# Bilinear field products: the second half of x's first tile on ScalarE's DMA queue, the first weights on SyncE's

## What was changed

The two loads change places: the second half of tile 0 is issued first on ScalarE's queue, and the first weights are issued second on SP's queue. Each keeps its semaphore, and nothing else differs.

```diff
             @block.sync
             def _(sp):
                 sp.dma_start(x_sb[:, 0:HEAD], x_rows[:, 0:HEAD]).then_inc(x_head_loaded, 16)
-                sp.dma_start(x_sb[:, HEAD:ROW], x_rows[:, HEAD:ROW]).then_inc(x_tile_loaded, 16)
+                sp.dma_start(w_first_fields, w_rows[:, 0:HEAD_FIELDS, :]).then_inc(w_first_loaded, 16)
                 for t in range(1, TILES):
...
             @block.scalar
             def _(act):
-                act.dma_start(w_first_fields, w_rows[:, 0:HEAD_FIELDS, :]).then_inc(w_first_loaded, 16)
+                act.dma_start(x_sb[:, HEAD:ROW], x_rows[:, HEAD:ROW]).then_inc(x_tile_loaded, 16)
```

## The computation

```python
# inputs (512, 50, 32) f32, bilinear_kernel (50, 32, 32) f32
x = jnp.reshape(inputs, (-1, 50, 32))
proj = jnp.einsum('bfe,feg->bfg', x, bilinear_kernel)
out = proj[:, :, None, :] * x[:, None, :, :]
return out.reshape(512, 50 * 50, 32)        # 163.84 MB
```

## The kernel as it stood

| what | value |
|---|---|
| time, median of 3 runs (lowest to highest) | 393.68 us (393.67 to 394.22) |
| the profiled execution: its own time, its span | 393.61 us, 391.8 us |
| VectorE busy | 328.1 us (84%) |
| TensorE matmul, GpSimd, ScalarE busy | 53.7, 26.2, 17.1 us |
| DMA: bytes, mean rate over the span | 167.36 MB, 427 GB/s |
| HBM read, written | 3.48 MB, 163.84 MB |
| DMA from 30 to 380 us | share 1.00, 434 GB/s |
| first weights (32 KB), issue to landing | 3.7 us |
| halves of tile 0 (400 KB each), median issue to landing | 3.8 us |

### One profiled run, no edit

The page is one execution under the profiler, slowest core; times in us unless marked ns, Lnnn a source line. Parts: engine busy times, 40 slices in busy tenths (PEclk is TensorE's granted clock), DMA queues, the critical chain, the costliest instruction groups (busy, mean ns, idle before and its releaser), DMA issues.

```text
span 391.8 us, 708 instructions
## 1 busy us (share of the span) xinstructions
PE 53.7 (14%) x174; PEld 35.2 (9%) x174; DVE 328.1 (84%) x67; ACT 17.1 (4%) x60; POOL 26.2 (7%) x14
## 2 busy tenths in 40 slices
PE   5512121221111200111012112021121000000000
PEld 4401010110100100110001001010010000000000
DVE  3999999999999998898989889898988989893000
ACT  2300000000000000000000000000000000000000
POOL 1896000000000000000000000000000000000000
DMA  8999999999989989899898999999999999999996
GB/s 311 410 429 429 450 418 450 470 406 441 470 376 466 460 388 465 388 465 459 388 465 389 465 453 394 465 459 394 459 394 459 459 394 459 394 459 459 394 465 273
DMA packets 6147, 167.36 MB, mean 427 GB/s; under 512 B 2176, under 2 KB 2176, under 8 KB 2816
## 3 DMA queue, kind: packets, MB, share of 16 engines
q1 hardware_dynamic: 5872, 167.29, 99.1%
q10 hardware_dynamic: 272, 0.03, 0.1%
HBM read 3.48 MB, written 163.84 MB: 427 GB/s over the span
## 4 chain that ended last, share of the span: by engine, by line
DMA 47%; DVE 29%; issue 11%; POOL 2%; PE 2%; ACT 0%; SPq 0%; DVEq 0%; POOLq 0%
DMA out_dram<-ring 46%; DVE ring L167 29%; POOL ring L141 2%; PE proj_ps L240 1%; DMA x_sb<-in_r_inputs_dram 1%; PE xT_ps L221 1%; PE xT_ps L224 0%; ACT proj_sb L197 0%; SPq L120 0%; DVEq L162 0%; POOLq L140 0%; SPq L122 0%
## 5 line engine op out<-in xcount | busy, mean ns | idle before, releaser
L167 DVE TENSOR_TENSOR ring<-x_sb,proj_ps 128x6400 f32<-128x6400 f32 (+3 forms) x66 | 327.4, 5023 | 28.0 <-DMA out_dram<-ring 22.7
L246 PE MATMUL proj_ps<-w_sb,xT 128*128 128x128 f32 (+1 forms) x100 | 37.3, 477 | 257.2 <-DVE ring L167 256.1
L246 PEld LDWEIGHTS proj_ps<-w_sb,xT 128*128 128x128 f32 (+1 forms) x100 | 25.2, 313 | 273.8 <-issue 271.1
L141 POOL TENSOR_TENSOR ring<-x_sb,proj_sb 128x1600 f32<-128x1600 f32 x7 | 24.8, 3577 | 8.9 <-ACT proj_sb L197 8.9
L189 ACT COPY xT<-xT_ps 128x128 f32<-128x128 f32 (+1 forms) x50 | 13.2, 265 | 277.2 <-PE xT_ps L224 277.2
L224 PE MATMUL xT_ps<-ident,x_sb 128*128 128x128 f32 (+1 forms) x50 | 21.3, 427 | 0.0
L224 PEld LDWEIGHTS xT_ps<-ident,x_sb 128*128 128x128 f32 (+1 forms) x50 | 11.1, 221 | 0.5
L240 PE MATMUL proj_ps<-w_first,xT_first 32*128 32x32 f32 x16 | 4.0, 400 | 0.0
L240 PEld LDWEIGHTS proj_ps<-w_first,xT_first 32*128 32x128 f32 x16 | 3.6, 320 | 1.0 <-issue 1.0
L221 PE MATMUL xT_ps<-ident,x_sb 128*32 128x128 f32 x8 | 2.0, 410 | 4.4 <-DMA x_sb<-in_r_inputs_dram 4.4
L150 DVE MEMSET w_sb<- 128x800 f32 x1 | 0.7, 725 | 1.0 <-PEq L276 1.0
(11 more groups left out here) (1 smaller groups left out, 0.1 us busy)
## 6 DMA issues: line engine op xcount, KB each, us to landing
out_dram<-ring SPq DMA_DIRECT2D x19, 7200.0 KB, 35.5
out_dram<-ring SPq DMA_DIRECT2D x1, 6400.0 KB, 22.3
out_dram<-ring SPq DMA_DIRECT2D x1, 5600.0 KB, 15.8
out_dram<-ring SPq DMA_DIRECT2D x3, 1600.0 KB, 5.6
out_dram<-ring SPq DMA_DIRECT2D x1, 4000.0 KB, 12.4
x_sb<-in_r_inputs_dram SPq DMA_DIRECT2D x3, 800.0 KB, 7.1
out_dram<-ring SPq DMA_DIRECT2D x1, 2400.0 KB, 7.1
x_sb<-in_r_inputs_dram SPq DMA_DIRECT2D x2, 400.0 KB, 3.8
```

Of the source, the lines that this page charges most:

```text
L141: nc.gpsimd.tensor_tensor(out=ring[:, f * ROW:(f + 1) * ROW].rearrange("p (j e) -> p j e", e=E), in0=x_sb[:, 0:ROW].rearrange("p (j e) -> ...
L167: nc.vector.tensor_tensor(out=ring[:, slot * ROW:(slot + fields) * ROW].rearrange("p (i j e) -> p i j e", i=fields, e=E), in0=x_sb[:, x_co ...
L246: last = nc.tensor.matmul(proj_ps[:, bank:bank + rows], xT[0:rows, (n % 2) * P:(n % 2 + 1) * P], w_sb[0:rows, f * E:f * E + rows], start=T ...
```

## Measured

About level: a run takes 0.19% more time than it did.

| what | before | after |
|---|---|---|
| time, median of 9 runs each (lowest to highest) | 393.71 us (393.52 to 394.68) | 394.60 us (394.40 to 394.77) |
| ratio after to before, 95% interval | | 1.0019 (1.0011 to 1.0028) |
| profiled execution: its own time, its span | 393.61, 391.8 us | 394.75, 392.9 us |
| first half of tile 0, issue to landing | 3.51 us | 4.43 us |
| first store issued | 10.65 us | 11.72 us |

What follows compares the result with a forecast made beforehand. The prediction took the DMA engines to bound the kernel, its end set by when the first store's data can begin. It summed 393.7 us plus 0.4 us of unhidden slip to 394.1 us, range 393.4 to 394.9.

Steps and rivals of the forecast that it cites:

- Sharing: Start of loads: first half of x, sharing evenly with another 0.41 MB at 442 GB/s, lands up to 0.93 us later.
- The weights: PE's second batch of transposes waits for weights behind the first half; first product and store slip 0.5 to 1.1 us.
- The second half itself: VectorE's first product waits for PE's projections until 6.31 us, so an earlier second half of x buys nothing.
- how much hides: First store's data begins right behind the loads, near 11.5 us; some slip hides there, 0.4 us of 0.8 reaches the end.
- the strongest way to the other side: First store's begin set wholly by its issue, weights cost PE more: 1.2 us slip, nothing hidden, 394.9 us; no own chance.
- its three cases: Whole kernel time: faster by over 0.2%, chance 0.08; within 0.2%, 0.63; slower by over 0.2%, 0.29.

## Review

### Why the prediction was right in direction and range, and which step failed

**What bounds the kernel, and the main cause.** The prediction said that the DMA engines bound the kernel and that time which they lose at the start is not given back. That held. The change makes the kernel 0.89 us slower (393.71 to 394.60 us) because the first half of x, which TensorE waits for, now starts together with 400 KB more on the other queue and lands 0.92 us later (4.43 us after its issue instead of 3.51). The first store is issued 1.07 us later, and the DMA engines, which run out of loads near 11.5 us, leave 1.12 us of their time between 11 and 13 us unused. Two runs show that the late first store is enough to explain the time: with all loads as before and TensorE merely given four needless transposes, the store came 0.72 us late and the kernel took 0.75 us more; with the first weights put behind the second half, the store came 4.93 us late and the kernel took 4.81 us more.

**Sharing.** The prediction took the first half to land up to 0.93 us later, 0.41 MB at 442 GB/s, if the two loads share evenly. TensorE began 0.92 us later. When only 200 KB were put on the other queue, it began 0.34 us later; when the second half stood behind the weights there, and so did not start together with the first, 0.16 us later (4.54 us). The packet records of the changed kernel show the even shares: from 3 to 4 us, 65 packets of the first half start and 68 of the second, all of 3,200 bytes. The Trainium skill, "DMA: Bandwidth & Descriptors", section "Queues, rings and completion order", says that each DMA engine takes turns between the queues for which it has work; the trace of the changed kernel agrees, with these shares and with a second half that lands 4.7 us after its issue beside a first half at 4.4.

**The weights.** The prediction let the first weights, now behind the first half, hold TensorE's second batch of transposes and called the whole slip 0.5 to 1.1 us, taking 0.8. They held it for 0.14 us net, and the slip was 1.07 us, the top of that range. That the weights are not the main cause shows in two runs: moved alone, they left TensorE's begin (4.23 us) and the store's issue (10.50 us) no later than before; with them taken off SyncE's queue again and the second half still first on ScalarE's, TensorE began at 5.28 us all the same. Moved alone they did cost 0.64 us, by another way: the DMA engines ran at 262 to 289 GB/s from 3 to 6 us, and the loads ended late. After the whole change these microseconds ran at 404 to 426 GB/s and the loads ended on time, so that cost is not part of the 0.89 us.

**The second half itself.** The prediction said that an earlier second half buys nothing, since VectorE's first product waits for TensorE's projections. After the change the first product does still wait for the projections, until 7.38 us. But the second half was not earlier: sharing with the first, it landed 5.4 us into the execution (4.7 us after its issue at 0.73), against 5.3 before (4.1 after 1.17), so what an earlier one would buy was not tested. And there was little to spare the other way: when the second half stood behind the weights on the other queue, it landed so late that the first product waited for it until 7.73 us, and the kernel took 0.68 us more.

**The step that failed: how much hides.** The prediction saw 0.85 us between the first store's issue and its first data, found the last loads just ahead of it, and concluded that the store stood behind the loads, so that half of a 0.8 us slip would hide. It does not hide. After the change the loads are through by 11.5 us, yet the store, issued at 11.72 us, sends its first packet 0.87 us later, the same as before. With the first weights put behind the second half, the DMA engines were idle from 11.6 us to the store's issue at 15.58 us and beyond, and it took 0.88 us again. So this delay is what a store takes to begin with nothing ahead of it, and in the kernel before the loads just happened to end when the store was able to begin. What reached the end was 0.9 us of a 1.07 us slip, not 0.4 of 0.8. The predicted 394.1 us was 0.5 us low, and its rise of 0.4 us less than half of the measured one, for that reason; the time stayed in the range of 393.4 to 394.9 us because its upper end was set by the case with nothing hidden. That case, the strongest way to the other side (394.9 us), was right that nothing hides and had the slip 0.13 us too large. The Trainium skill, "DMA: Bandwidth & Descriptors", Specifications, gives about 0.6 us to the first byte for transfers issued from these two queues. The trace has 0.87 us from the start of the issuing instruction and 0.50 us from its end (0.37 us for one store), and that section of the Trainium skill does not say from which of the two it counts.

**Same or slower.** The outcome lies at the edge that the prediction drew at 0.2%: the ratio is 1.0019, and its interval, 1.0011 to 1.0028, holds the edge but not 1. The likeliest of its three cases, within 0.2%, can't be told here from a slowdown just beyond it.

**What stays open.** The slip of 1.07 us was read in two single executions, which took 393.61 and 394.75 us, 1.14 us apart; in these nothing hides. The medians differ by 0.89 us, and the 0.18 us between that and the slip are within the scatter of single executions (393.52 to 394.68 us before). Whether a tenth or two hides in the others was not resolved.

### What to carry to other kernels

When a kernel is bound by DMA to its last microsecond, price a change at the start by when the first store can be issued, and ask for every load ahead of it who waits for it: a second queue does not add bandwidth, it only decides who shares, and a load on the critical path should not start together with one that nobody is waiting for. A store that begins right behind the last load is not thereby waiting for it: take the delay from issue to data from a place where the DMA engines were idle before it is called slack. Small rows between two large loads of one queue went with 0.64 us of extra time here, and at the very start of a second queue with none that shows; behind a large load of the second queue they came so late that the kernel lost 4.81 us. Nor do the costs of a two-part move add up: 0.68 and 0.64 us alone, 0.89 together, each by a different wait.

### What the runs showed of the hardware

- With 32 KB of weights in rows of 128 bytes between two 400 KB loads of one queue, and no other queue at work, the DMA engines moved 262 to 289 GB/s from 3 to 6 us, where the kernel before moved 371 to 454. The rows themselves ran only from 3.1 to 3.9 us, so they are not shown to be the whole cause. The same 32 KB cost no rate that shows when they were first on the other queue (371 to 454 GB/s), or had the 400 KB load of the other queue beside them (404 to 426 GB/s).
- The other way round, those 32 KB behind the second half on ScalarE's queue landed 8.3 us after their issue. TensorE waited 4.16 us for them while the DMA engines went on at 417 to 419 GB/s, about 1.7 MB or two tiles of x. A small transfer beside a large one does not get through first. The packet records show why: from 5.00 to 8.25 us, 221 packets of 128 bytes from one queue start and 208 of 6,400 bytes from the other, about one for one, so that each small row waits for the turn of a large one (0.24 us).
- A store's first packet starts 0.87 or 0.88 us after its issue begins, in seven of the eight kernels traced, whether the loads before it had just ended (0.87 us before the change) or the engines had been idle for four microseconds (0.88 us). The exception is the run with the first weights alone, where it stood behind loads for 1.40 us.
- With eight extra transposes TensorE worked from 4.42 us on without a pause, and from about 7.3 us eight matmuls of the projection took 1.07 us where 1.91 us were needed before. The granted clock reads 1.00, the higher level of 2.4 GHz, on both sides of that point and in the kernel before, which was as steadily busy (6.60 of 6.68 us from 4.30 us on) and did not speed up, so that column does not show what changed. From 11 us on the column reads 0.50, the lower level of 1.2 GHz, and there two matmuls of 128 by 128 take 0.77 us, as they do in the kernel before at 1.00.
